# Another order of the opening of a cross-attention block: norm rows, weight splits, softmax pieces

**Profiler page.** One profiled execution on the slowest core, in us unless ns is written; L12 is line 12 of the kernel. 1 busy time (PEld: TensorE's weight loads), 2 busy tenths in 40 slices (PEclk: granted clock), 3 DMA queues, 4 the chain that ended last, 5 costly groups with the idle time before them and its releaser, 6 DMA issues.

```text
span 713.4 us, 29958 instructions
## 1 busy us (share of the span) xinstructions
PE 672.8 (94%) x12192; PEld 622.7 (87%) x12192; DVE 405.2 (57%) x942; ACT 502.7 (70%) x996; POOL 461.3 (65%) x540
## 2 busy tenths in 40 slices
PE   2789999999999999999989999999999999699997
PEld 1778998999999999899989999999999998699996
DVE  3455555555555555656555555555555555478884
ACT  2577777777777777787776777777777777477675
POOL 3376666666666666666666666666666666858782
PEclk9999999999999999999999999999999999999999
DMA  8424111110000111111111111111111101000011
GB/s 207 136 70 98 31 32 33 29 28 20 23 24 24 28 29 31 31 38 38 38 37 37 35 36 35 35 35 35 35 35 35 29 21 29 15 2 27 25 29 38
DMA packets 25624, 28.47 MB, mean 40 GB/s; under 512 B 7520, under 2 KB 15712, under 8 KB 25568
## 3 DMA queue, kind: packets, MB, share of 16 engines
q1 hardware_dynamic: 25568, 27.67, 15.9%
HBM read 8.79 MB, written 2.10 MB: 15 GB/s over the span
## 4 chain that ended last, share of the span: by engine, by line
PE 49%; DVE 17%; ACT 12%; issue 11%; POOL 7%; DVEq 1%; DMA 1%; POOLq 0%; SPq 0%; ACTq 0%
PE ring L836 11%; POOL fold L379 7%; PE ring L920 7%; PE ps_m L940 6%; DVE mx L658 6%; PE ring L854 5%; PE ring L907 4%; ACT kT L475 4%; DVE P L662 4%; PE ring L1012 4%; PE ps_s L884 3%; ACT qT L475 3%; DVE ol L674 3%; PE ps_s L1000 3%; PE ring L1000 3%
## 5 line engine op out<-in xcount | busy, mean ns | idle before, releaser
L379 POOL TENSOR_TENSOR fold<-P 128x512 f32<-128x512 f32 x64 | 82.7, 1292 | 182.0 <-ACT P L488 178.8
L667 DVE TENSOR_REDUCE sm<-fold 128x16 f32<-128x128 f32 x64 | 18.3, 286 | 205.5 <-POOL fold L379 205.5
L488 ACT ACTIVATE P<-P 128x512 f32<-128x512 f32 x128 | 80.9, 632 | 61.1 <-DVE P L662 61.0
L389 POOL TENSOR_TENSOR P<-P,rs 128x1024 f32<-128x1024 f32 x64 | 121.9, 1905 | 0.7 <-DVE rs L669 0.7
L504 ACT ACTIVATE oh<-ring 128x512 fp32r<-128x512 f32 x128 | 69.5, 595 | 72.2 <-PE ring L920 71.9
L674 DVE TENSOR_TENSOR ol<-ring,oh 128x512 fp32r<-128x512 f32 x128 | 80.5, 671 | 51.5 <-ACT oh L504 51.5
L662 DVE TENSOR_TENSOR P<-ps_s,mx 128x512 f32<-128x512 f32 x128 | 88.5, 692 | 6.4
L658 DVE TENSOR_REDUCE mx<-ps_s 128x8 f32<-128x512 f32 x128 | 87.5, 683 | 2.8 <-PE ps_s L884 1.7
L379 POOL TENSOR_TENSOR fold<-fold 128x256 f32<-128x256 f32 (+1 forms) x128 | 76.4, 597 | 10.0
L907 PE MATMUL ring<-ident,P 128*128 128x128 f32 x512 | 74.6, 279 | 6.2 <-ACT kT L475 3.3
L475 ACT ACTIVATE qT<-ring 128x512 f32<-128x512 f32 x128 | 72.4, 592 | 8.4 <-PE ring L836 6.7
(11 more groups left out here) (193 smaller groups left out, 2086.5 us busy)
## 6 DMA issues: line engine op xcount, KB each, us to landing
vy<-vx SPq DMA_DIRECT2D x64, 256.0 KB, 3.8
out<-xs SPq DMA_DIRECT2D x16, 128.0 KB, 1.8
cx<-in_ctx SPq DMA_DIRECT2D x16, 96.0 KB, 3.2
raw_q<-in_L_xattn_Wq SPq DMA_DIRECT2D x2, 512.0 KB, 5.7
raw_o<-in_L_xattn_Wo SPq DMA_DIRECT2D x8, 128.0 KB, 7.3
raw_k<-in_L_xattn_Wk SPq DMA_DIRECT2D x1, 512.0 KB, 5.2
raw_v<-in_L_xattn_Wv SPq DMA_DIRECT2D x1, 512.0 KB, 7.1
wp_raw<-in_L_xattn_Wp SPq DMA_DIRECT2D x1, 512.0 KB, 9.0
```

The lines of the kernel that those rows point to most:

```text
L379: pool.tensor_tensor(fold[i][:, :, :], src[:, :, 0:n], src[:, :, n:2 * n], ALU.add).then_inc(fold_done, 1)
L389: pool.tensor_tensor(v, v, rs[:, p, :].unsqueeze(2).broadcast_to([128, H, N]), ALU.mult).then_inc(p_norm, 1)
L488: act.activation(v, v, ACT.Exp, scale=SCALE).then_inc(exp_done, 1)
```

**Old kernel.**

| quantity | before |
|---|---|
| device time, median of 3 (lowest to highest) | 713.54 us (713.25 to 714.9) |
| profiled execution: its time, its span | 715.17 us, 713.4 us |
| TensorE busy over the span | 672.8 us, 94% |
| ScalarE, GpSimd, VectorE busy | 502.7, 461.3, 405.2 us |
| TensorE busy from 0 to 14.6 us | 0.66 us |
| TensorE busy from 30 to 36.5 us | 3.65 us |
| TensorE busy from 36.5 to 51 us, granted clock | 13.07 us, 0.88 |

**Computes.**

```python
def _ln(x, g, b):
    m = jnp.mean(x, axis=-1, keepdims=True)
    v = jnp.var(x, axis=-1, keepdims=True)
    return (x - m) * jax.lax.rsqrt(v + EPS) * g + b
def _attn(xq, xc, Wq, Wk, Wv, Wo, bo):            # 16 heads of 64
    ...
    scores = jnp.einsum('bnhd,bshd->bhns', q, k) * scale
    attn = jax.nn.softmax(scores, axis=-1)
    out = jnp.einsum('bhns,bshd->bnhd', attn, v).reshape(B, N, HEADS * D_HEAD)
    return out @ Wo + bo
def _geglu_ff(x, Wp, bp, Wf, bf):
    h = x @ Wp + bp
    a, gate = jnp.split(h, 2, axis=-1)
    return a * jax.nn.gelu(gate, approximate=False) @ Wf + bf
x = _attn(_ln(x, g1, b1), _ln(x, g1, b1), Wq1, Wk1, Wv1, Wo1, bo1) + x
x = _attn(_ln(x, g2, b2), context, Wq2, Wk2, Wv2, Wo2, bo2) + x
x = _geglu_ff(_ln(x, g3, b3), Wp, bp, Wf, bf) + x
```

**Patch.** The loads of the first LayerNorm's gain and offset are issued right behind the first x, and the second x goes ahead of the value weight. VectorE splits the query weight and the first normalised x before it takes statistics of the second x, and takes the maxima of both score pairs before the first sums. ScalarE copies the first normalised x ahead of the key weight's split and interleaves group 1's projection copies with the exponentials. The output weight's split (0, 3) leaves the prologue for step 0 on both engines, and VectorE's sums of pair 1 move to step 0 with it.

```diff
@@ block.sync
             load_x(0)
+            load_norm(0, g1, b1, g_in)
             load_w(0, 0, Wq1)
             load_w(0, 1, Wk1)
-            load_norm(0, g1, b1, g_in)
+            load_x(1)
             load_w(0, 2, Wv1)
-            load_x(1)
             load_x(2)
             load_w(0, 3, Wo1)
@@ block.scalar, step
                     v_copies(J + 1, 1 - par, (3,))
+                if isinstance(J, int) and J == 0:
+                    split_weight(0, 3)
                 if isinstance(J, int) and J in W2_STEPS:
@@ block.scalar, prologue
             split_weight(0, 0)
+            xt_half(0, 0, 0)
             split_weight(0, 1)
-            xt_half(0, 0, 0)
             qk_copies(0, 0)
             split_weight(0, 2)
             qk_copies(0, 1)
             xt_half(1, 1, 0)
+            v_copies(0, 0, (0,))
             exp(0, 0, 0)
-            v_copies(0, 0, (0,))
+            v_copies(0, 0, (1, 2))
             exp(0, 0, 1)
-            v_copies(0, 0, (1, 2, 3))
-            split_weight(0, 3)
+            v_copies(0, 0, (3,))
+            qk_copies(1, 0, (0,))
             exp(0, 1, 0)
+            qk_copies(1, 0, (1, 2))
             exp(0, 1, 1)
-            qk_copies(1, 0)
+            qk_copies(1, 0, (3,))
             qk_copies(1, 1)
@@ block.vector, step
                 norm_aggregate(J + 3)
+                if isinstance(J, int) and J == 0:
+                    sums(0, 1)
+                    split_weight(0, 3)
                 if more:
                     sums(J + 1, 0)
@@ block.vector, prologue
             norm_first(0)
             norm_apply(0, 0, True)
+            split_weight(0, 0)
+            xt_rest(0, 0, 0, ps_m)
             norm_first(1)
-            split_weight(0, 0)
             split_weight(0, 1)
-            xt_rest(0, 0, 0, ps_m)
             norm_apply(1, 0)
-            norm_first(2)
             split_weight(0, 2)
             xt_rest(1, 1, 0, ps_m)
             maxes(0, 0)
+            norm_first(2)
+            maxes(0, 1)
             sums(0, 0)
-            maxes(0, 1)
-            split_weight(0, 3)
-            sums(0, 1)
             dve.wait_ge(x_in[3], 16)
```

**Effect.** New time over old: 0.9967, so close to no change.

The changed kernel took 712.72 us (median of 22 runs, 710.6 to 714.8) against 714.88 us for the kernel before (22 runs, 712.79 to 716.85): ratio 0.9967, 95% interval 0.9958 to 0.9977. It is faster, by 2.2 us where 8 were forecast.

The account below looks back on a forecast made before the run. The prediction took TensorE to set the time from 62 us on, with the change acting only before that. From 713.5 us it took 5.3 and 3.2 and added 0.5, giving 705.5 us, range 703 to 708.5.

Parts of the forecast that it names:

- first term: At the start: neither wait remains, so projections start at 9 to 9.5 instead of 14.66 us, saving 5.3 us.
- second term: Between 30 and 51 us: earlier maxima and projection drains let GpSimd's fold move from 47.13 to about 43.9, saving 3.2 us.
- The price for the wait: At the matmuls of 50.95 us: TensorE waits longer and may run some at the slower rate, costing 0.5 us.
- Whatever the opening saves or loses should be carried to the end: From 62 us on TensorE sets the time, busy 19.97 of 20 us, so the opening's gain should stay whole.

**Why the prediction was wrong.**

**The main cause of the measured gain is the earlier start.** With the loads and the order of the first splits alone the kernel took 709.56 us against 714.61 (ratio 0.9938); with everything but that it took 715.21 (1.0009). The rest of the change gains nothing. Whether the order of the loads or that of the splits carries the start was not tried apart.

**The first term was right in kind, too large in size.** It said that without the wait for the second x, and with the norm row early, the projections start at 9 to 9.5 instead of 14.66 us, 5.3 us. They start at 10.77, 3.9 us (10.37 to 10.83 in five more traces with the new start). The term that was mis-sized is the delay of the query weight: two 64 KB rows ahead of it were put at 1 us, and ScalarE could begin on the weight 2.7 us later (8.42 against 5.73; 2.3 later in two other traces). The step also took GpSimd as free of the norm row. GpSimd still waited 2.07 us for it, until 6.95 us, but the transposes behind it ended at 9.28 us, ahead of the weight, so this did not set the start.

**The second term failed: "That gives 3.2 us at the matmuls of 50.95".** These are the 42 projections of step 0. The step was right that the 18 projections ahead of them move up (from 36.50 to 29.93 us, more than the 4.5 us it gave them) and that the chain then turns to GpSimd's fold. It took the fold as able to start as soon as GpSimd's earlier work would be done in the old order, and it left out that the change itself moves that work: the sums of pair 1, the second half of the first group's softmax, now stand behind VectorE's second maximum, and the output weight's split stands beside the fold. VectorE's timeline, changed kernel:

```profile
38.19 0.69 DVE L666 TENSOR_TENSOR P<-ps_s,mx 128x512 f32<-128x512 f32 x1
38.80 0.24 DVE L638 BATCH_NORM_AGGREGATE mv<-stats 128x2 f32<-128x6 f32 x2
38.95 0.25 DVE L671 TENSOR_REDUCE sm<-fold 128x16 f32<-128x128 f32 x1
39.24 0.25 DVE L673 RECIPROCAL rs<-sm 128x16 f32<-128x16 f32 x1
40.58 3.13 DVE L622 TENSOR_TENSOR W0ol<-raw_o,W0oh 128x512 fp32r<-128x512 f32 x2 [1.09 <-ACT W0oh L460]
44.87 0.29 DVE L671 TENSOR_REDUCE sm<-fold 128x16 f32<-128x128 f32 x1 [1.15 <-POOL fold L379]
```

and GpSimd's:

```profile
35.64 1.28 POOL L379 TENSOR_TENSOR fold<-fold 128x256 f32<-128x256 f32 x2
39.58 1.91 POOL L389 TENSOR_TENSOR P<-P,rs 128x1024 f32<-128x1024 f32 x1 [2.65 <-ACT P L488]
41.44 1.73 POOL L379 TENSOR_TENSOR fold<-P 128x512 f32<-128x512 f32 x1
43.25 1.59 POOL L379 TENSOR_TENSOR fold<-fold 128x256 f32<-128x256 f32 x2
```

The fold of pair 1 ends at 36.92 us, VectorE sums it only at 38.95, and GpSimd stands idle for 2.65 us. (The row names ScalarE's exponential as the releaser; the program has the normalising wait for VectorE's reciprocal, which ends at 39.49, just ahead of it.) Then the output weight's split runs beside the next fold, and both take longer: the split 3.13 us where it takes 1.28 in the idle time, the fold's first part 1.73 instead of 1.28. The Trainium skill says the same: "SBUF — State Buffer", section "Who interferes with whom", has a VectorE instruction with two SBUF inputs contend with a GpSimd instruction that reads SBUF. The trace agrees, with the numbers just given. (The kernel before had such an overlap too: its split took 2.87 us beside GpSimd's normalising, but not on the chain.)

So beyond the start's 3.9 us the projections gained 1.0 us, not 3.2. Executions differ in the opening; counted from the first scores, the stretch up to the 42 projections is 27.28 us in the kernel before and 26.10 in the changed one (26.11 in a second trace), so 1.2 us. The early start alone already brings it to 26.29, since the 18 projections ahead of it then run at a granted clock of 1.00 in 2.39 us and not at 0.56 in 3.92; the rest adds 0.2. In the changed kernel with the sums ahead of the second maximum the stretch is 24.68 us, with the split moved into idle time 25.34, and with both 24.01, 3.3 us less than before. So the forecast saving was there to be had: moving the sums alone gives back 1.4 us of it, moving the split alone 0.8.

**The price for the wait was put at 0.5 us and was 1.5.** TensorE waited 2.70 us ahead of the 42 projections, and they took 6.75 instead of 5.21 us, at a granted clock of 0.84 from 43 to 54 us. In eight traces waits of 0.65 us (three) and 1.33 (one) were followed by 5.21 to 5.22 us, waits of 1.93 (one) and 2.70 to 2.71 (three) by 6.56 to 6.76. The second term's 1.0 less this 1.5 leaves no gain; with everything but the early start the 42 projections begin 1.25 us earlier than before and end 0.3 us later. With the sums moved ahead of the maximum and the split into idle time, the wait was 0.65 us and the kernel took 709.04 us, 2.2 less than the changed kernel's 711.23 beside it, by the medians.

**"Whatever the opening saves or loses should be carried to the end" did not hold.** In the first trace of the changed kernel the lead was 4.0 us in steps 0 and 1, 2.7 from step 2 on and 1.5 from step 31 on. The first loss is a gap of 1.10 us in the scores at 92 us, in which TensorE waits for nothing that the profile shows. The second is at the end of the attention: a gap of 1.24 us instead of 0.83, and then 24 output matmuls after a wait that took 5.46 us instead of 4.55. A row that says that TensorE is busy for 19.97 of 20 us tells that it is the bottleneck there; it does not tell that an earlier TensorE finds no new gap. A second trace of the same kernel had the lead at 5.6 us past step 2, without the first gap, and 4.4 at the end. With the early start alone only the first loss is there (4.0 us of lead at step 2, 4.8 at the end). How much of the measured 2.2 us such losses explain on the average is open.

**What to carry to other kernels.**

When a change moves an engine's small piece of work (here sums of 0.5 us), look for who waits for it, not for how long it takes: it sat behind a maximum, GpSimd idled 2.65 us, TensorE 2.70, and the slower clock took 1.5 more. Time a rearranged opening in parts: here one part carried all of the gain, and both saved the same slow stretch, so their savings did not add. And a split of a weight belongs where neither VectorE nor GpSimd is on the chain, not just where there is room on one of them.

**What the runs showed that was not expected.**

TensorE's gap near 90 us appears in five of the six traces with the early start (1.10, 1.44, 1.37, 1.12 and 1.12 us) and in neither of the two with the old one. Where it appears, a packet of 0.02 MB on the instruction queue moved some 2 to 3 us ahead of the gap's end, and about 8 to 8.5 us after the one before it (read in windows of half a microsecond). In the changed kernel's first trace this was the one packet between 90.5 and 91.0 us, and the matmuls went on at 93.09:

```profile
q8 instruction: 1, 0.02, 12.8%
```

Where the gap is missing the packet ahead of the same scores came 5.5 to 6 us after the one before it (at 86.0 to 86.5 us in the second trace of the same kernel). This suggests that TensorE stood for want of instructions, but does not show it: the kernel before has packets 8.5 us apart as well (at 78.0 and 86.5 us) with no such gap behind them. Why that packet is late in one execution and not in another, no run shows. The Trainium skill, "Runtime: NRT & Kernel Launch", section "Instruction fetch mechanics", calls the cost of going from one 16 KiB block of instructions to the next mostly hidden. Here, if it is that, it was not hidden, with 1.1 to 1.4 us.

Executions of one kernel differ in the opening as well: from the start of the first projections to the first scores TensorE took 8.16 us in one trace of the changed kernel and 9.17 in the other. The difference is in the first 24 projections, which took 4.49 us in the one and 5.51 in the other.
